# Norm statistics taken earlier, one power per norm pair, and a reordered flow stage in a six-stage transformer kernel

### What is the reference?

```python
x = x + 0.5 * _L0_ffn_ref(_layernorm(x), ...)     # stage 1: SiLU-gated feed-forward
x = x + _L0_attn_ref(_layernorm(x), ...)          # stage 2: "mixing", a scan over time (RWKV)
x = x + 0.5 * _L0_ffn_ref(_layernorm(x), ...)     # stage 3: as stage 1
x = x + 0.5 * _L1_ffn_ref(_layernorm(x), ...)     # stage 4: "experts", 8 of them, top 2
x = x + _L1_attn_ref(_layernorm(x), ...)          # stage 5: "flow", causal linear attention
x = x + 0.5 * _L1_ffn_ref(_layernorm(x), ...)     # stage 6: experts again, same weights

def _layernorm(x, axis=-1, eps=1e-05):
    m = jnp.mean(x, axis=axis, keepdims=True)
    v = jnp.var(x, axis=axis, keepdims=True)
    return (x - m) / jnp.sqrt(v + eps)

# inside _L1_ffn_ref: its own norm of the normalised x, which also is the residual
residual = x
mu = jnp.mean(x, axis=-1, keepdims=True)
var = jnp.mean((x - mu) ** 2, axis=-1, keepdims=True)
xn = (x - mu) * jax.lax.rsqrt(var + EPS) * ln_gamma + ln_beta
...
return residual + mixed
```

### What was edited?

- VectorE takes the variances of chunks 0 to 5 in the last full step of stages 1, 2 and 3, instead of those of chunks 0 to 6 in the closing step (`LATE` chunks are left for the end).
- For the expert stages VectorE also forms v(1 + eps) + eps^2, whose power -0.5 is the product of both norms' factors. GpSimd takes that one power in the four parts; what only the residual needs (`keep`, `shift`) goes into `keep_part`, with a semaphore of its own, for chunk 0 behind the second part and for the other seven behind the fourth.
- For flow the parts are cut along flow's own chunks (0, 1, 2 to 3, 4 to 7), so that ScalarE waits for the first part alone.
- Mixing's memsets go from the start of mixing to the end of stage 1. Flow's two memsets on GpSimd go from the start of flow to between two of the parts, and TensorE waits for them later. Half of the weights' low parts (`low_fold`) moves from the end of stage 3 to its start.
- In flow, VectorE's third `turn` of the chunk behind goes ahead of the reciprocals of the chunk in front, and ScalarE loads the table of the exponential ahead of its wait for `pr2`.
- Fillers at the ends of stages 1, 3 and 4 shrink from 9, 20 and 20 matmuls to 2, 2 and none, one in flow from 6 to 3, and 8 new ones stand in the experts' first chunk.

```diff
...
         STRIDED = (5, 6)
+        LATE = {1: 1, 2: 2, 3: 2, 4: 2, 5: 1, 6: 1}
...
-                chunks = (slice(0, 1), slice(1, 2), slice(2, NCH - 1), slice(NCH - 1, NCH))[n]
-                part = lambda whole: chunk_cols(whole[:, :], chunks, number if number == 6 else 0)
-                v, e, h = part(var), part(eps), part(neghalf)
-                link(pool.tensor_tensor(part(veps), v, e, ALU.add))
-                link(pool.tensor_tensor(part(rstd), part(veps), h, ALU.pow))
+                split = NCH - LATE[number]
+                parts = ((0, 1), (1, 2), (2, split), (split, NCH)) if number != 5 else ((0, 1), (1, 2), (2, 4), (4, 8))
+                part = lambda whole: chunk_cols(whole[:, :], slice(*parts[n]), number if number in STRIDED else 0)
+                h = part(neghalf)
+                if S is MO:
+                    link(pool.tensor_tensor(part(rr), part(v2), h, ALU.pow))
+                    link(pool.tensor_tensor(part(nbias2), part(nmean), part(rr), ALU.mult))
+                else:
+                    link(pool.tensor_tensor(part(veps), part(var), part(eps), ALU.add))
+                    link(pool.tensor_tensor(part(rstd), part(veps), h, ALU.pow))
+                    link(pool.tensor_tensor(part(nbias), part(nmean), part(rstd), ALU.mult))
+                pool.memset(pool_spare[:, :], 0.0).then_inc(LN.rstd, 1)
+
+            def keep_part(number, chunks):
+
+                def link(instruction):
+                    norm_chain.link(instruction)
+
+                part = lambda whole: chunk_cols(whole[:, :], chunks, number if number in STRIDED else 0)
+                link(pool.tensor_tensor(part(veps), part(var), part(eps), ALU.add))
+                link(pool.tensor_tensor(part(rstd), part(veps), part(neghalf), ALU.pow))
                 link(pool.tensor_tensor(part(nbias), part(nmean), part(rstd), ALU.mult))
-                if S is MO:
-
-
-                    link(pool.tensor_tensor(part(r2), part(rstd), part(rstd), ALU.mult))
-                    link(pool.tensor_tensor(part(r2), v, part(r2), ALU.mult))
-                    link(pool.tensor_tensor(part(r2), part(r2), e, ALU.add))
-                    link(pool.tensor_tensor(part(v2), part(r2), h, ALU.pow))
-                    link(pool.tensor_tensor(part(rr), part(rstd), part(v2), ALU.mult))
-                    link(pool.tensor_tensor(part(nbias2), part(nmean), part(rr), ALU.mult))
-                    link(pool.tensor_scalar(part(keep), part(rstd), 0.5, 1.0, ALU.mult, ALU.add))
-                    link(pool.tensor_scalar(part(shift), part(nbias), 0.5, None, ALU.mult))
-                pool.memset(pool_spare[:, :], 0.0).then_inc(LN.rstd, 1)
+                link(pool.tensor_scalar(part(keep), part(rstd), 0.5, 1.0, ALU.mult, ALU.add))
+                link(pool.tensor_scalar(part(shift), part(nbias), 0.5, None, ALU.mult))
+                pool.memset(pool_spare[:, :], 0.0).then_inc(LN.keep, 1)
...
                     pool.wait_ge(LN.var, 2 * number - (n < 3))
+                    if number == 5 and n == 2:
+                        pool.wait_ge(MO.x, NCH + CREDIT)
+                        pool.memset(fl.cum1, FLOW_EPS).then_inc(S.init, 1)
+                        pool.memset(fl.cum2, FLOW_EPS).then_inc(S.init, 1)
                     rstd_part(S, number, n)
+                    if S is MO and n == 1:
+                        keep_part(number, slice(0, 1))
+                if S is MO:
+                    keep_part(number, slice(1, NCH))
                 if number == 2:
...
                     pool.memset(mo.wT, 0.0)
+                    low_fold((2, 3))
...
                             low_fold((0, 1))
-                        if number == 3 and not lead:
-                            low_fold((2, 3))
                 pipeline(pool, first, NCH, step, led=number == 1)
...
                 pool.wait_ge(S0.bias_rows, CH // (2 * P) + 2 * TILES)
-                pool.memset(fl.cum1, FLOW_EPS).then_inc(S.init, 1)
-                pool.memset(fl.cum2, FLOW_EPS).then_inc(S.init, 1)
                 by_head = "p (g d) -> p g d"
...
                 scale, bias = (rr, nbias2) if number in (4, 6) else (rstd, nbias)
-                if tiles[0] == 0 and isinstance(c, int) and c < first + 3:
-                    parts = (3, 4, 4) if number == 5 else (1, 2, 4)
+                parts = (1, 2, 3, 4) if number == 5 else (1, 2, 4)
+                if tiles[0] == 0 and isinstance(c, int) and c < first + len(parts):
                     act.wait_ge(LN.rstd, 4 * (number - 1) + parts[c - first])
...
                     if now:
+                        act.preload_act_table_set("natural_log_exp_and_others")
                         act.wait_ge(S.pr2, b + 1)
                         A(fl.cum2, psum[:, 3 * CH:5 * CH], ACT.Copy).then_inc(S.snap2, 1)
-                        act.preload_act_table_set("natural_log_exp_and_others")
                         act.wait_ge(S.con, b + 1)
...
-                chunks = slice(NCH - 1, NCH) if last else slice(1 if number == 1 else 0, NCH - 1)
-                dve.wait_ge(LN.bn, NCH * number - 1 - (not last))
-                variance_of(chunks, number if number == 6 else 0, LN.var)
-
-            def variance_of(chunks, number, sem):
+                split = NCH - LATE[number]
+                chunks = slice(split, NCH) if last else slice(1 if number == 1 else 0, split)
+                dve.wait_ge(LN.bn, NCH * number - 1 - (0 if last else LATE[number]))
+                variance_of(chunks, number if number == 6 else 0, LN.var, number in (4, 6))
+
+            def variance_of(chunks, number, sem, twice=False):
...
                 link(STT(out=m, in0=m, scalar=0.25, in1=m, op0=ALU.mult, op1=ALU.mult))
-                STT(out=v, in0=v, scalar=1.0 / P, in1=m, op0=ALU.mult, op1=ALU.add).then_inc(sem, 1)
+                last = STT(out=v, in0=v, scalar=1.0 / P, in1=m, op0=ALU.mult, op1=ALU.add)
+                if twice:
+                    link(last)
+                    last = TS(part(v2[:, :]), v, 1.0 + LN_EPS, LN_EPS * LN_EPS, ALU.mult, ALU.add)
+                last.then_inc(sem, 1)
...
+            def mixing_init():
+
+                dve.memset(tm.XN[:, 0:1], 0.0)
+                dve.memset(tm.PM[:, 0:1], FAR)
+                dve.memset(tm.SA[:, 0:1], 0.0)
+                dve.memset(tm.SB[:, 0:1], 0.0).then_inc(TM.init, 1)
+
             def ffn0(S, first, number):
...
                 def step(i, p, lead, mid, lag):
-                    if lag and not mid:
-                        variances(number + 1, False)
                     if mid:
...
                                 op0=ALU.mult, op1=ALU.mult).then_inc(S.h, 1)
+                            if not lead and j == 1:
+                                variances(number + 1, False)
                     if lead and not mid:
...
                             TT(f0.hlo[:, u, :], f0.h[:, u % 2, :], f0.hhi[:, u, :], ALU.subtract).then_inc(S.hlo, 1)
+                        if not mid and number == 1:
+                            mixing_init()
                         wait_apart(dve, S.x, i + CREDIT)
...
                 w, u = wneg[:, 0:1], tvec[:, 1:2]
-                dve.memset(tm.XN[:, 0:1], 0.0)
-                dve.memset(tm.PM[:, 0:1], FAR)
-                dve.memset(tm.SA[:, 0:1], 0.0)
-                dve.memset(tm.SB[:, 0:1], 0.0).then_inc(S.init, 1)
                 dve.wait_ge(S.init, 1)
...
                 def step(i, p, far, lead, mid, lag):
-                    if lag and not mid:
-                        variances(number + 1, False)
                     n, o = 1 - p, p * CH
...
                             fold_a()
+                    if lag and mid and not lead:
+                        variances(number + 1, False)
                     if lag:
...
                                 if isinstance(i, int) and i < first + 1:
-                                    dve.wait_ge(LN.rstd, 4 * number - (3 if i + 1 == first else 0))
+                                    dve.wait_ge(LN.keep, number - (3 if i + 1 == first else 2))
                             k = tile_of(i + 1 - first, ZADD.index(u), number)
...
                         row_dots(a + 1, fl.qk[:, a % 2, :], psum[:, CH:3 * CH], fl.den, S.pr, S.den1)
+                    if 0 <= c:
+                        turn(c, 3)
+                    if a < NCH:
                         dve.wait_ge(S.den1, a + 1)
...
                         TS(fl.rn, fl.r1, place[:, a:a + 1], None, ALU.mult).then_inc(S.rn, 1)
-                    if 0 <= c:
-                        turn(c, 3)
                 leave(NCH - 1)
...
                     if lag and not mid:
-                        keep_busy(9 if number == 1 else 20, 1)
+                        keep_busy(2, 1)
                 pipeline(pe, first, NCH, step, led=number == 1)
...
                                 pe.wait_ge(S.xlo, i + 1)
+                            if u == 5 and not lag:
+                                keep_busy(8, 5)
```

(9 more changed lines are left out.)

### What does the profiler show before the change?

How to read it: one execution, slowest core, us unless ns; L and a number is a source line. 1 busy time by engine, 2 the same in 40 slices (tenths; PEclk the granted TensorE clock), 3 DMA queues, 4 the chain that set the end, 5 groups by cost and what they waited for, 6 DMA issues and landing times.

```text
span 974.2 us, 14428 instructions
## 1 busy us (share of the span) xinstructions
PE 880.7 (90%) x4013; PEld 467.5 (48%) x4023; DVE 719.0 (74%) x1537; ACT 637.0 (65%) x1153; POOL 600.2 (62%) x608
## 2 busy tenths in 40 slices
PE   7989888778988999999998788888888899999998
PEld 6745353354543444444444455555544344444443
DVE  6956579984656888888863477777776788888884
ACT  3178689977855888778783444344323788888884
POOL 2065676667568776666775364444457867667674
PEclk9999987998997999999999999999999899999999
DMA  8000000000002222222110000000000312222230
GB/s 220 12 1 0 0 1 1 1 0 2 0 1 87 87 88 88 87 87 69 54 52 0 1 1 0 1 1 1 1 0 7 137 50 82 98 98 98 98 98 23
DMA packets 27407, 42.12 MB, mean 43 GB/s; under 512 B 5320, under 2 KB 19036, under 8 KB 27356
## 3 DMA queue, kind: packets, MB, share of 16 engines
q1 hardware_dynamic: 27356, 41.52, 13.1%
HBM read 39.15 MB, written 2.36 MB: 43 GB/s over the span
## 4 chain that ended last, share of the span: by engine, by line
PE 38%; issue 19%; DVE 18%; POOL 13%; ACT 10%; DVEq 1%; SPq 1%; ACTq 0%; DMA 0%; POOLq 0%
PE bank L1487 9%; PE bank L1489 9%; PE bank L1488 8%; POOL arena L810 5%; DVE arena L1333 4%; ACT bank L1003 3%; POOL rstd L712 3%; PE bank L1743 2%; PE bank L1707 1%; DVE stats L1175 1%; ACT arena L995 1%; DVE arena L1380 1%; DVE arena L1379 1%; PE bank L1582 1%; ACT Z L907 1%
## 5 line engine op out<-in xcount | busy, mean ns | idle before, releaser
L790 POOL TENSOR_TENSOR arena<-arena 128x512 f16<-128x512 f32 x256 | 293.3, 1159 | 118.2 <-ACT arena L995 117.3
L1333 DVE TENSOR_TENSOR arena<-bank,arena 128x512 f32<-128x512 f32 x256 | 172.9, 686 | 75.9 <-ACT bank L1003 58.0
L995 ACT ACTIVATE arena<-arena 128x512 f16<-128x512 f32 x256 | 160.6, 627 | 77.6 <-DVE arena L1333 76.7
L1003 ACT ACTIVATE bank<-bank,eb 128x512 f32<-128x512 f32 x256 | 166.2, 653 | 9.0 <-PE bank L1489 8.3
L1487 PE MATMUL bank<-arena,ew1hi 128*128 128x512 f16 x256 | 98.2, 384 | 5.1 <-DVE arena L1333 5.1
L817 POOL TENSOR_TENSOR arena<-arena 128x512 f32<-128x512 f32 (+1 forms) x24 | 32.7, 1374 | 110.8 <-DVE arena L1451 87.1
L1489 PE MATMUL bank<-arena,ew1lo 128*128 128x512 f16 x256 | 98.3, 384 | 0.0
L1488 PE MATMUL bank<-arena,ew1hi 128*128 128x512 f16 x256 | 98.3, 384 | 0.0
L1487 PE MATMUL bank<-arena,ew2hi 128*128 128x512 f16 x256 | 97.6, 381 | 0.0
L1488 PE MATMUL bank<-arena,ew2hi 128*128 128x512 f16 x256 | 97.5, 381 | 0.0
L1489 PE MATMUL bank<-arena,ew2lo 128*128 128x512 f16 x256 | 97.4, 380 | 0.0
(11 more groups left out here) (277 smaller groups left out, 1893.9 us busy)
## 6 DMA issues: line engine op xcount, KB each, us to landing
arena<-wrows SPq DMA_DIRECT2D x64, 512.0 KB, 5.5
X<-in_L_attn_x_dram SPq DMA_DIRECT2D x8, 256.0 KB, 4.2
out_dram<-X SPq DMA_DIRECT2D x8, 256.0 KB, 5.5
arena<-in_L_ffn_ew_dram SPq DMA_DIRECT2D x2, 512.0 KB, 6.8
arena<-in_L_ffn_ew_dram SPq DMA_DIRECT2D x1, 1024.0 KB
wrows<-arena SPq DMA_DIRECT2D x16, 16.0 KB
arena<-in_L_ffn_gens_dram SPq DMA_DIRECT2D x1, 192.0 KB, 2.5
arena<-in_L_ffn_w_gate_dram SPq DMA_DIRECT2D x1, 192.0 KB, 2.7
```

What stands on the lines that cost most here:

```text
L790: pool.tensor_tensor(mo.hlo[:, u % 8, :], mo.hw[:, u % 4, :], mo.hhi[:, u % 8, :], ALU.subtract).then_inc(S.hlo, 1)
L995: A(mo.hhi[:, u % 8, :], mo.hw[:, u % 4, :], ACT.Copy).then_inc(S.hhi, 1)
L1003: A(bank[MM1_BANK[u]][:, :], bank[MM1_BANK[u]][:, :], ACT.Gelu, scale=1.0 / WS, bias=eb1[:, u:u + 1]).then_inc(S.gelu, 1)
L1333: TT(mo.hw[:, u % 4, :], bank[MM1_BANK[u]][:, :], mo.wB[:, p, u // EB, :], ALU.mult)\
```

### How long did it take before?

| | PE | DVE | ACT | POOL |
|---|---|---|---|---|
| busy us | 880.7 | 719.0 | 637.0 | 600.2 |
| share of the span | 90% | 74% | 65% | 62% |

### What was predicted before the run?

The prediction took GpSimd's chain of powers to bound most stages' starts and a ring of VectorE, TensorE and ScalarE to bound flow. Its terms summed to 33.5 us saved: 943 us, range 933 to 953.

### Did it help?

New time over old: 0.972, so faster.

The changed kernel takes 951.26 us (median of 4 runs, 949.64 to 952.69) beside 977.07 us for the kernel before on the same chip (median of 4, 975.89 to 983.15): a ratio of 0.972, 95% interval 0.968 to 0.977. The profiled execution took 950.32 us, with a span of 948.6 us at a mean granted clock of 0.976. The forecast was 943.0 us.

A forecast was written before the change was run, and what follows sets the result against it.

The forecast's parts named there:

- Flow's ring: Flow, each chunk: table load leaves the chain, 8 times, -8 us; third turn ahead of reciprocals, 6 times 1.2, -7 us.
- The reciprocals' later result: Flow: reciprocals' result comes 2.6 us later, but its product isn't wanted until TensorE has done some 8 us of other work.
- The slower outcome: Flow and openings: reciprocals' delay reaching the second cumulative sum (+16 us), half clock (+20); about 980 us, chance of slower 0.02.
- Flow's opening: Start of flow: TensorE waits for memsets until 526.55, the last sum of x is ready at about 521.4: -5 us.
- The slower outcome's second half: Openings of three stages and of flow: with fewer fillers TensorE runs at half clock, +20 us, eating the openings' 17 us.
- The experts: Stage 4's start: shorter chain of powers and early variances, -8 us, and -1 us from a shorter ramp at half clock.
- The step that the prediction had right: Experts' start: ScalarE starts when free, weights arrive sooner, GpSimd's first low part could start at 299.8 instead of 307.80.
- The step that failed: Experts: the earlier start counted in full as gain, -8 us, and -1 us from a shorter ramp at half clock.
- The prediction's bound of this stage: Experts' start: GpSimd's first low part sits behind eight powers; the new chain ends at about 296, so -8 us.
- Mixing: Start of mixing: with variances ready GpSimd's chain starts as its last subtraction ends, without 3.5 us of idle time: -3.5 us.
- Stages 3 and 6: Stage 3 starts behind ScalarE's folds and the last sum, -0.5 us; stage 6's first chunk waits for weights, about 0.5 us.

### Why the time fell by 26 us and not by 33.5

The largest part of the gain is that flow's ring of ScalarE, VectorE and TensorE, in which each engine waits for the next once per chunk, lost two waits that stood on it: 2.34 us a chunk and 13.9 us in all. With these two moves alone made in the kernel before, the whole took 967.0 us instead of 977. The first work of the experts gives 7.2 us more, flow's opening 4.3 and mixing 2.3; flow's last two chunks take 2.8 back.

The main cause of the shortfall is TensorE's clock. TensorE ran at one of two levels, full or half clock, and in several places it worked at half clock right behind the place where a wait had gone, which cost what the sum had already counted as won. For flow's last chunk an experiment shows this (2.8 us), for flow's opening two executions at full clock do (1.4 us). In the experts it is read from the rows, behind a wait that came first; in mixing the runs don't settle it. Another 1.1 us is a count: the ring's waits were counted in more chunks than have a full period.

**Flow's ring: right, and the largest term.** The prediction counted 1.05 us for the table load in eight chunks and 1.2 us for the third turn in six, 15 us. The time between two chunks' last sums fell from 25.21 to 22.87 us. With the table load alone put back it was 23.95, with the turn alone put back 24.13; so the two were worth 1.08 and 1.26 us, and they add up. With both moves made in the kernel before, and nothing else, the whole took 967.01 us where the kernel before takes 977, and the period was 22.87 too. Five full periods and the 2.2 us that the first chunk saves behind the opening make 13.9 us; the last two steps give nothing (19.71 us instead of 19.92 even where fillers held the clock, and 11.8 instead of 11.6). The Trainium skill's page "ScalarE: Activation LUTs", section "What ACT_TABLE_LOAD costs", measures about 1283 ns for one load whatever the set; the trace agrees, 1.28 us.

**The reciprocals' later result: harmless, as argued.** The slower outcome named in the prediction, 16 us if the reciprocals' 2.6 us of delay reached the second cumulative sum, did not come. TensorE's matmuls of that sum start without a wait in the kernel after, 2.0 us behind the end of the product that they need (GpSimd's, at 658.85), and the states behind the turn wait 0.21 us:

```profile
653.91 1.95 PE L1773 MATMUL bank<-arena,until 128*128 128x512 f32 x4 [0.21 <-DVE arena L1430]
...
660.88 1.02 PE L1766 MATMUL bank<-arena,until 128*128 128x512 f32 x2
```

**Flow's last chunk: not in the sum, and it gives back 2.6 us.** The step from chunk 5 to chunk 6 (counted from 0) took 19.92 us before and 22.51 after. TensorE's timeline of the kernel after:

```profile
689.86 0.43 PE L1850 MATMUL bank<-arena,until 128*128 128x64 f32 x2 [1.23 <-ACT arena L1063]
...
690.35 1.94 PE L1773 MATMUL bank<-arena,until 128*128 128x512 f32 x4
...
694.89 0.66 PE L1871 MATMUL bank<-ident,arena 128*128 128x128 f32 x4 [2.61 <-POOL arena L830]
...
696.80 3.78 PE L1773 MATMUL bank<-arena,until 128*128 128x512 f32 x4 [1.25 <-POOL arena L823]
```

and its windows there, and at the opening of flow (from:to, us, busy time, granted clock):

```profile
692.00:705.00 13.00, 9.15 (x30) 0.74 0.01 2
505.00:520.00 15.00, 13.23 (x49) 0.89 0.00 0
```

With the last chunk there is little other work for TensorE. It stands 1.23, 2.61 and 1.25 us in the 8 us before 696.80, and the four states that take 1.96 us in any other chunk then take 3.78: half of full clock, until about 702.5. The granted clock of the stretch is 0.74, and was 0.87 in the matching stretch of the kernel before. Ten fillers in the longest of these gaps brought the granted clock to 1.00, the states to 1.98 us and the step to 19.71, and the whole to 948.14 us (3.1 less; the intervals of the two ratios overlap, so it is the step that shows it). That the cost is the clock and not the waits is shown by the wait of 1.25 us, which stays.

In the kernel before the clock fell in that chunk too, but one group of states earlier, in time that TensorE would otherwise have spent waiting for GpSimd (the 2.61 us above):

```profile
719.31 0.43 PE L1827 MATMUL bank<-arena,until 128*128 128x64 f32 x2 [2.31 <-ACT arena L1050]
...
719.81 3.63 PE L1750 MATMUL bank<-arena,until 128*128 128x512 f32 x4
...
725.18 1.98 PE L1750 MATMUL bank<-arena,until 128*128 128x512 f32 x4 [1.25 <-POOL arena L810]
```

It is the earlier table load that moves this stretch to where it costs. With the load alone put back into the kernel after, the wait was 2.31 us again, the states behind it took 3.63 us, the next ones 1.98 and the step 19.71; with the turn alone put back and the load left early, the wait was 1.23 us and the step took 22.14. So the same move wins 1.08 us in each period and gives some 2.8 us back at the end.

**Flow's opening: 5 us forecast, 4.3 measured.** The transposes that waited for memsets start 5.7 us sooner after the experts' last sum. The change takes away 23 fillers there, and the forecast didn't let it cost anything in the likeliest case; the four matmuls behind the transposes then took 1.91 us, where they take 1.03 at full clock, and the granted clock was 0.89. The same instructions with the same waits ran at full clock (1.00) in two other executions, one with the variances put back to the closing step and one with flow's turn put back; from the transposes to the group of eight matmuls that follows those four, the opening took 3.8 us there and 5.2 here. So 1.4 us hang on which of two levels the clock has there, and that isn't fixed by the code of the opening. The moved memsets and the fillers taken away were not tried by themselves. The slower outcome's second half, 20 us from half clock in four openings, is right in kind and far too large in size.

**The experts: 9 us forecast, 7.2 measured.** The step that the prediction had right is the start: with a shorter chain ScalarE normalises chunk 0 without a wait, the weights come sooner, and GpSimd's first low part starts 9.35 us sooner after the last sum of stage 3 (8 forecast, and 1 for a shorter stretch of half clock). The step that failed is that all of this stays. Two single-engine timelines of the kernel after show the wait that TensorE meets next:

```profile
303.00 1.03 DVE L1402 TENSOR_TENSOR arena<-arena 128x32 f32<-128x32 f32 x1
304.07 1.10 DVE L1403 TENSOR_TENSOR arena<-arena 128x32 f32<-128x32 f32 x1
...
306.28 0.71 PE L1749 MATMUL bank<-ident,arena 128*8 128x128 f32 x4 [2.45 <-DVE arena L1409]
```

TensorE stands 2.45 us for the gate of chunk 1, whose small operations on VectorE take 1.03 and 1.10 us, where the same shape took 0.18 at 305.82. They end at 304.03 and 305.17, right behind two products of GpSimd that end at about 303.96 and 305.13. The Trainium skill's page "SBUF — State Buffer", section "SBUF: two separate sides", says that a VectorE operation with two inputs in SBUF and a GpSimd operation that reads SBUF share one pair of ports as an exclusive lock, and that the second waits for the whole instruction of the first; these rows agree.

These two slow operations are not new. In the kernel before they took as long, but TensorE was late, partly at half clock, and still had earlier work, so that the transposes behind them waited for nothing:

```profile
314.01 1.03 DVE L1379 TENSOR_TENSOR arena<-arena 128x32 f32<-128x32 f32 x1
315.07 1.11 DVE L1380 TENSOR_TENSOR arena<-arena 128x32 f32<-128x32 f32 x1
...
318.07 0.60 PE L1723 MATMUL bank<-ident,arena 128*8 128x128 f32 x4
```

Behind its wait TensorE ran its matmuls 0.43 us apart instead of 0.22, from 306.78 to about 310, half clock again. Against the last sum of stage 3, its matmuls came 11.5 us sooner than in the kernel before ahead of that wait, 8.9 us behind it and 7.5 us behind the half clock; 7.2 are left at the end of the stage.

How the 7.2 us divide was tried in part. With the variances put back to the closing step, the experts took 232.6 us, 2.9 more than in the kernel after; with both powers put back into the parts, 232.5, 2.8 more. Each moves ScalarE's start, by 2.2 and 1.1 us, and half clock on TensorE makes more of it: the weights come 3.6 and 2.8 us later. So the early variances and the single power each do a part. What the moved fold does was not tried.

The prediction's bound of this stage, the chain of powers ahead of the low parts, is true of the kernel before (the low part starts at 23.82 us after the last sum of stage 3, right as the chain ends at 23.73) and no longer true after: the chain ends at 13.1, and the low part comes at 14.5, held by ScalarE. With both powers back the chain ended at 16.3 and the low part came at 17.3, still held by ScalarE. So the single power earns its time in the first part, at ScalarE's start, and not by the chain's end.

**Mixing: 3.5 us forecast, 2.3 measured.** GpSimd's first product comes 3.2 us sooner after the last sum of stage 1; with the variances put back to the closing step, it comes 3.9 us later again. But at VectorE's scan behind it only 1.3 us are left, since the scan waits 1.78 us for TensorE. TensorE's windows in the kernel after, while it does 32 matmuls of one column and then the first four of 512:

```profile
124.70:131.00 6.30, 6.30 (x36) 0.58 0.00 0
131.00:134.70 3.70, 3.70 (x7) 0.50 0.00 0
```

The granted clock was 1.00 ahead of these small matmuls. In the kernel before it fell there too (0.71, then 0.50), but nothing waited for it, since GpSimd was later still. With the fillers in flow's last chunk, which changes nothing in mixing, the execution in the profile was granted 0.84 and 0.81 in the same two stretches: the small matmuls took 3.73 us instead of 6.11, the scan waited for nobody, and mixing took 109.5 us, 3.6 less than before. So the size of the forecast was that of GpSimd's wait alone, and TensorE is the second limit behind it. That the clock decides how much of the 3.5 us comes isn't shown: with the same mixing code, the stage took 109.7 us in an execution where the scan waited 1.46 us, and 110.3 in one where it waited for nobody, and the old code took 113.1 in one profile and 112.1 in another.

**Stages 3 and 6** came out near what was said, 0.4 and 0.3 us; for stage 3 that is less than its scatter between executions.

The shortfall by terms: mixing 1.2, experts 1.8, opening of flow 0.7, ring 1.1, flow's last two chunks 2.8, the rest 0.2: 7.8 of the 7.9 us between the 33.5 forecast and the 25.6 of the two spans.

### What carries over to other kernels?

Waits that stand on a ring (engines that wait for each other in a circle) once per chunk can be priced one by one from the timeline, and they add up, if each has its own releaser; count them over the full periods and leave the last chunks out. An opening that is shortened gives back part of its gain at the next limit, so read what stands second (here TensorE behind GpSimd, and VectorE's small gate operations) before the whole wait goes into the sum. When fillers go, a wait is shortened, or a stage's tail thins out, look at TensorE's granted clock behind that place in the new profile: the stretch at half clock can move from where TensorE had time to spare to where it sets the pace. If it did, try a few matmuls in the longest gap there.

### What did the runs show of the hardware?

- The granted clock fell at several short waits with work between them: 1.23, 2.61 and 1.25 us of idle time within some 8 us, then four matmuls in 3.78 us instead of 1.96, half clock until about 702.5. Ten fillers of 2.32 us in the second gap were enough to hold 1.00. With the table load late, the first of these waits was 2.31 us, and the clock fell right behind it.
- The same instructions ran at full clock in some executions and partly at half clock in others: the changed opening of flow took 5.2 us in four profiles (granted 0.89 in the one shown) and 3.8 in two (1.00), and 32 matmuls of one column took 3.73 us in two profiles of the changed kernels and 4.8 to 6.3 in four.
- In the kernel after, the clock fell while TensorE was busy without a gap, with matmuls of one column: 1.00 ahead of them, 0.58 during them, 0.50 behind.
- VectorE operations on 128x32 elements took 1.03 and 1.10 us beside GpSimd's products, and 0.18 us when those had ended.
- GpSimd's power costs by the elements in a row: 5.35 us for 128x28 (4.81 in two other runs), 1.02 us for 128x4, where a product of such shapes takes about 0.2.
